# Splat and wavelet convolution kernel: input in three pieces, row profiles in PSUM, a first tile normalised by three engines, a reordered middle, and results shared with GpSimd

### What does this kernel compute?

```python
x = x + _L0_conv_ref(_gn(x), sigma_x, sigma_y, opacity)
x = x + _L1_conv_ref(_gn(x), dw_w, dw_b, pw_w, pw_b, cv_w, cv_b)

# L0: each 48 x 48 patch is a sum of 2304 gaussian kernels, one for each pixel
z = -0.5 * (xx2 / sx2 + yy2 / sy2)
kernel = jnp.exp(z) / (2.0 * jnp.pi * jnp.sqrt(sx2 * sy2))
kernel = kernel / kernel.max(axis=(1, 2), keepdims=True)
kt = _grid_sample_translate(kp, tx, ty)               # kp: kernel padded to 48 x 48
out = jnp.einsum('bpc,phw->bchw', colors * opacity, kt)
out = jnp.clip(out, 0.0, 1.0)

# L1: Haar transform, depthwise 3x3, pointwise, full 3x3, GELU, inverse Haar transform
t = sub.reshape(B, C4, H // 2, W // 2)                # 4 subbands of 48 x 48, C4 = 128
t = _conv2d(t, dw_w, dw_b, groups=C4, pad=1)
t = _conv2d(t, pw_w, pw_b, groups=1, pad=0)
t = _conv2d(t, cv_w, cv_b, groups=1, pad=1)
t = jax.nn.gelu(t, approximate=False)
return _haar_idwt(ll2, ch2, cv2, cd2)
```

### Which lines change?

It makes these edits at once. The second half of the first pixels comes as 1536 and then 768 pixels with a semaphore of its own, and its statistics are taken in two steps. The profile terms `ey` and `gy` lie in PSUM. Tile 0 is normalised in thirds by VectorE, ScalarE and GpSimd, and its first splats are issued between its transposes. The subbands of tile 2 are sent ahead of the second moments. In the middle, ScalarE starts `depth_hi(0)` ahead of the last two clips, and takes the first GELU between two groups of squares; TensorE waits for fewer clips ahead of the convolutions; VectorE does `residual(2, 1)` behind `depth_lo(0)` and `gelu_bias`. At the end GpSimd makes the results of images 0 and 1, VectorE those of images 2 and 3.

```diff
+        LAST = 2 * SP - 2 * STATS
-        ey = prof[:, 0:EY].rearrange("p (j a h) -> p j a h", j=NJ, a=NA)
-        gy = gprof[:, 0:CH * NRW].rearrange("p (j a h) -> p j a h", j=NJ, a=NA)
+        ey = psum[:, 2 * 512:2 * 512 + EY].rearrange("p (j a h) -> p j a h", j=NJ, a=NA)
+        gy = psum[:, 4 * 512:4 * 512 + CH * NRW].rearrange("p (j a h) -> p j a h", j=NJ, a=NA)
...
+        FIRST_TURNS = {1: 3, 4: 4}
-        HI_AFTER = {2: [(0, 0)], 3: [(0, 1), (0, 2)], 4: [(0, 3)], 5: [(0, 4)],
+        HI_AFTER = {0: [(0, 0)], 1: [(0, 1)], 2: [(0, 2)], 4: [(0, 3)], 6: [(0, 4)],
-        LO_AFTER = {5: [(0, 0), (0, 1), (0, 2)], 6: [(0, 3)], 7: [(0, 4)],
+        LO_AFTER = {2: [(0, 0)], 3: [(0, 1)], 4: [(0, 2)], 6: [(0, 3)], 8: [(0, 4)],
+        POOL_RESULTS = 2
+        NORM = PATCH // 3
...
+        def columns_back(eng, b):
+            kb = piece(k1[b % 2], b)
+            k2b = k2[:, 0:4 * quarter(b) * PATCH].rearrange("p (x n) -> p x n", x=2)
+            for dc, op in enumerate((ALU.add, ALU.subtract)):
+                ins = eng.tensor_tensor(k2b[:, dc].rearrange("p (h r w) -> p r h w", r=2, w=PATCH),
+                                        kb[:, 0:4:2].rearrange("p r (h w) -> p r h w", w=PATCH),
+                                        kb[:, 1:4:2].rearrange("p r (h w) -> p r h w", w=PATCH), op)
+            return ins
...
@@ sync
-            for n in range(2):
+            for at, to, part_in in ((0, SP, x_in[0]), (SP, LAST, x_in[1]), (LAST, 2 * SP, x_last)):
...
             subbands(1)
+            subbands(2)
             moments(1)
-            subbands(2)
             subbands(3)
@@ gpsimd
-                out_, in_ = norm_tile(q, 0, 0, HALF)
+                out_, in_ = norm_tile(q, 0, *((0, HALF) if q else (2 * NORM, 3 * NORM)))
...
+            def result(b):
+                pool.wait_ge(k1_done, b + 1)
+                if b == 0:
+                    pool.wait_ge(tpad_left, B)
+                    pool.wait_ge(tpad_right, B)
+                else:
+                    pool.wait_ge(res_done, b)
+                link(columns_back(pool, b))
+                link(pool.tensor_scalar(k2, k2, 0.5, None, ALU.mult))
+                pool.wait_ge(x1_in[b], 64)
+                for dc in range(2):
+                    xv = r_sb[:, b % 2, :].rearrange("p (h w) -> p h w", w=W)[:, :, dc:W:2]
+                    k2b = k2[:, SUB * dc:SUB * (dc + 1)].rearrange("p (h w) -> p h w", w=PATCH)
+                    ins = pool.tensor_tensor(xv, k2b, xv, ALU.add)
+                ins.then_inc(res_done, 1)
...
-            first_sums(0)
-            for b in range(1, B - 1):
+            for b in range(POOL_RESULTS):
                 first_sums(b)
+                result(b)
+            first_sums(2)
@@ scalar
-                out_, in_ = norm_tile(q, t, 0 if t else HALF, PATCH)
+                out_, in_ = norm_tile(q, t, *((0, PATCH) if t else (HALF, PATCH) if q else (NORM, 2 * NORM)))
...
-            for g in range(1, NG):
-                clip_low(3, g)
+            clip_low(3, 1)
+            clip_low(3, 2)
             depth_hi(0)
+            clip_low(3, 3)
+            clip_low(3, 4)
             tap0(1)
             squares(2, 0)
+            gelu_back(0, range(1))
             squares(2, 1)
-            gelu_back(0, range(1))
@@ tensor
-            for m in range(TB):
+            for m in range(3):
                 turn(0, m)
             for t in range(TILES):
                 for n in range(CH):
                     splat(t, n)
+                    if t == 0 and n in FIRST_TURNS:
+                        turn(0, FIRST_TURNS[n])
...
-            pe.wait_ge(relu_done, TILES * NG)
+            pe.wait_ge(relu_done, TILES * NG - 2)
@@ vector
-            link(records(0, SP, 2 * SP, (SP - ACT_STATS) // STATS))
+            records(0, SP, LAST, (SP - ACT_STATS) // STATS)
+            dve.wait_ge(x_last, 32 * PB)
+            link(records(0, LAST, 2 * SP, (LAST - ACT_STATS) // STATS))
...
                 kernel(n)
+                if n == 0:
+                    dve.wait_ge(scale1, 1)
+                    out_, in_ = norm_tile(0, 0, 0, NORM)
+                    dve.tensor_scalar(out_, in_, gn1[:, 1:2], gn1[:, 2:3], ALU.mult, ALU.add).then_inc(xh_dve, 1)
...
-            residual(2, 1)
             for g in range(ND):
                 depth_lo(0, g)
             gelu_bias()
+            residual(2, 1)
...
-            result(0)
-            for b in range(1, B):
-                result(b)
+            for b in range(POOL_RESULTS, B):
+                last_sums(b)
```

More of the change, by code:

```diff
@@ L242, in splat_wavelet_kernel @@
         x_in = [sem(f"x_in{n}") for n in range(3)]
+        x_last = sem("x_last")
         w_in = sem("w_in")
@@ L252, in splat_wavelet_kernel @@
         var1, scale1, xh_pool, xh_act = sem("var1"), sem("scale1"), sem("xh_pool"), sem("xh_act")
+        xh_dve = sem("xh_dve")
         prod_done, kt_hi_done, kt_lo_done = sem("prod_done"), sem("kt_hi_done"), sem("kt_lo_done")
@@ L412, in _ @@
                         p0 = 64 * b + 32 * half
-                        sp.dma_start(x_sb[p0:p0 + 32, 0, SP * n:SP * (n + 1)],
-                                     xv[b, half, :, SP * n:SP * (n + 1)]).then_inc(x_in[n], 16)
+                        sp.dma_start(x_sb[p0:p0 + 32, 0, at:to], xv[b, half, :, at:to]).then_inc(part_in, 16)
             for b in range(PB):
@@ L848, in turn @@
                 at = TB * t + m
-                if m == 0:
+                if t == 0:
+                    if m == 0:
+                        pe.wait_ge(xh_dve, 1)
+                    if m == 1:
+                        pe.wait_ge(xh_act, 1)
+                    if m == 3:
+                        pe.wait_ge(xh_pool, 1)
+                elif m == 0:
                     pe.wait_ge(xh_act if t % 2 else xh_pool, t + 1 if t % 2 else t // 2 + 1)
-                if t % 2 == 0 and m == LOWER_TURN:
+                if t == 2 and m == LOWER_TURN:
                     pe.wait_ge(xh_act, t + 1)
@@ L1136, in finish_depth, with last_sums @@
                         depth_lo(b, g - 2)
-            def result(b):
+            def last_sums(b):
                 kb = piece(k1[b % 2], b)
[L1141 to L1146, removed]
+                dve.wait_ge(yp_in[b], 64)
+                dve.wait_ge(res_done, b - 1)
+                yb = piece(yp[b % 2], b)
+                if b == B - 1:
+                    dve.tensor_tensor(kb[:, 0:2], yb[:, 0:4:2], yb[:, 1:4:2], ALU.add)
+                link(dve.tensor_tensor(kb[:, 2:4], yb[:, 0:4:2], yb[:, 1:4:2], ALU.subtract))
                 if b < B - 1:
                     dve.wait_ge(k1_done, b + 1)
[L1149 to L1158, removed]
+                dve.wait_ge(res_done, b)
+                ins = columns_back(dve, b)
                 link(ins)
                 dve.wait_ge(x1_in[b], 64)
+                k2b = k2[:, 0:4 * quarter(b) * PATCH].rearrange("p (x n) -> p x n", x=2)
                 xr = r_sb[:, b % 2, 0:4 * quarter(b) * PATCH].rearrange("p (h w) -> p h w", w=W)
```

### What did one profiled run look like?

One profiled execution on the slowest core, in us unless ns is written; L12 is line 12 of the kernel. 1 busy time (PEld: TensorE's weight loads), 2 busy tenths in 40 slices (PEclk: granted clock), 3 DMA queues, 4 the chain that ended last, 5 costly groups with the idle time before them and its releaser, 6 DMA issues.

```text
span 256.2 us, 3452 instructions
## 1 busy us (share of the span) xinstructions
PE 206.8 (81%) x1349; PEld 128.1 (50%) x1349; DVE 210.7 (82%) x264; ACT 108.6 (42%) x179; POOL 88.5 (35%) x70
## 2 busy tenths in 40 slices
PE   1003899799999999991993994999999999999920
PEld 1002678478878888780441442444454445444500
DVE  2599878994699659999999776799889999993842
ACT  2516897314886293315069513832173125111100
POOL 0847999915500340005949121460000700210000
PEclk9999999999999999997698899799999999999995
DMA  7999300000050720000000499988322221869697
GB/s 190 226 229 188 101 3 0 0 9 4 4 188 12 135 54 0 3 0 1 0 0 3 62 197 235 232 201 127 69 47 49 46 46 38 140 180 210 184 240 209
DMA packets 12996, 24.73 MB, mean 97 GB/s; under 512 B 6690, under 2 KB 7732, under 8 KB 11828
## 3 DMA queue, kind: packets, MB, share of 16 engines
q1 hardware_dynamic: 9716, 19.58, 34.4%
q10 hardware_dynamic: 3264, 4.93, 8.6%
HBM read 6.16 MB, written 4.72 MB: 42 GB/s over the span
## 4 chain that ended last, share of the span: by engine, by line
DVE 39%; PE 21%; DMA 10%; ACT 10%; POOL 8%; SPq 7%; issue 3%; ACTq 1%; DVEq 0%; POOLq 0%
PE psum L936 16%; DVE psum L1107 9%; DVE acc L1107 9%; POOL kt L539 7%; DVE xt_u L1128 6%; DMA out_dram<-r_sb 4%; PE psum L879 3%; ACT cst L686 3%; DMA x_sb<-in_x_dram 3%; SPq L470 2%; SPq L454 2%; DMA ht<-hp 2%; DVE x_sb L1029 2%; DVE small L984 1%; DVE r_sb L1164 1%
## 5 line engine op out<-in xcount | busy, mean ns | idle before, releaser
L936 PE MATMUL psum<-xt_u,cv_t 128*128 128x470 f16 (+5 forms) x540 | 112.5, 367 | 13.2 <-DVE xt_u L1128 9.2
L936 PEld LDWEIGHTS psum<-xt_u,cv_t 128*128 128x128 f16 x540 | 52.1, 100 | 64.2 <-issue 15.0
L879 PE MATMUL psum<-kt,xt_u 128*128 128x280 f16 (+14 forms) x648 | 75.6, 274 | 1.9 <-POOL kt L539 1.8
L1107 DVE SCALAR_TENSOR_TENSOR psum<-xh_t,dwc,psum 128x2304 f32<-128x2304 f32 (+2 forms) x45 | 66.3, 1499 | 2.3 <-ACT psum L713 1.5
L879 PEld LDWEIGHTS psum<-kt,xt_u 128*128 128x128 f16 x648 | 59.1, 99 | 16.4 <-POOL kt L539 2.6
L733 ACT ACTIVATE kt<-psum,small 128x480 f32<-128x480 f32 (+1 forms) x20 | 14.7, 734 | 61.3 <-PE psum L936 61.3
L1107 DVE SCALAR_TENSOR_TENSOR acc<-xh_t,dwc,acc 128x2304 f32<-128x2304 f32 (+2 forms) x15 | 22.4, 1533 | 4.2 <-ACT acc L713 4.0
L671 ACT ACTIVATE r_sb<-psum,small 128x480 f32<-128x480 f32 (+1 forms) x20 | 12.0, 638 | 28.1 <-PE psum L879 28.1
L582 POOL TENSOR_TENSOR hp<-kt 128x1152 f32<-128x1152 f32 x3 | 7.9, 2636 | 46.4 <-DMA kt<-kt 46.4
L857 PE MATMUL psum<-cst,xh_t 128*128 128x128 f32 x72 | 13.3, 314 | 4.8 <-POOL xh_t L532 3.5
L1164 DVE SCALAR_TENSOR_TENSOR r_sb<-ht,r_sb 128x1152 f32<-128x1152 f32 (+1 forms) x8 | 9.3, 1206 | 8.4 <-DMA r_sb<-x_sb 8.3
(11 more groups left out here) (126 smaller groups left out, 205.4 us busy)
## 6 DMA issues: line engine op xcount, KB each, us to landing
ht<-hp SPq DMA_DIRECT2D x16, 288.0 KB, 5.9
kt<-kt ACTq DMA_DIRECT2D x12, 288.0 KB, 4.5
r_sb<-x_sb SPq DMA_DIRECT2D x12, 288.0 KB, 6.3
out_dram<-r_sb SPq DMA_DIRECT2D x12, 288.0 KB, 4.8
x_sb<-in_x_dram SPq DMA_DIRECT2D x8, 288.0 KB, 7.7
x_sb<-in_x_dram SPq DMA_DIRECT2D x4, 576.0 KB, 16.3
cvw<-in_L_conv_cv_w_dram SPq DMA_DIRECT2D x1, 576.0 KB, 19.0
x_sb<-x_sb SPq DMA_DIRECT2D x2, 288.0 KB, 5.0
```

The lines of the kernel that those rows point to most:

```text
L879: last = pe.matmul(o[:, lo - r0:hi - r0, c0:c1], xt[:, xs, t % 2, n, :], src[:, lo - ROWS[a][0]:hi - ROWS[a][0], :], start=(first and (xs, ...
L936: last = pe.matmul(o[:, h0 - r0:h1 - r0, c0:c1], cv_t[:, ws, t, :], u[:, b % 2, us, h0 + dr:h1 + dr, c0 + dc:c1 + dc], start=(t == TAP_ORD ...
L1107: return dve.scalar_tensor_tensor(rows, tap_in(b, t)[:, g0:g1], tap_w(t), rows, ALU.mult, ALU.add)
```

### What were the times without the change?

| | before |
|---|---|
| median of 3 runs | 258.3 us |
| the profiled execution's own time | 257.98 us |
| its span | 256.2 us |
| TensorE busy | 206.8 us (81%) |
| VectorE busy | 210.7 us (82%) |
| ScalarE busy | 108.6 us (42%) |
| GpSimd busy | 88.5 us (35%) |

### What happened to the run time?

Run time went down by 4.7%.

| | before | after |
|---|---|---|
| median | 258.93 us (4 runs, 256.62 to 260.24) | 247.13 us (4 runs, 244.67 to 247.27) |
| ratio to before | | 0.953, 95% interval 0.944 to 0.962 |
| span of the profiled execution | 256.2 us | 245.4 us |
| splats done (start of the matmul behind them) | 115.83 us | 114.24 us |
| second image's convolution starts | 160.13 us | 154.79 us |

What follows compares the result with a forecast made beforehand. The prediction took VectorE to lead behind the first splats and TensorE's convolutions from about 160 us. Its terms, 2 + 5 + 4 = 11 us saved, gave 247.0 us, range 242.0 to 252.0.

Steps and rivals of the forecast that it cites:

- The start: Up to the first GroupNorm scale: profiles in PSUM and statistics begun on part of the second half save about 2 us.
- The middle: From 118 us: six subtractions freed from GpSimd's sums; 5 us kept for the start of the second image's convolution.
- The reserve for the moments: Before the second convolution: 8 us less subtraction time counted as only 5 us, as the moments' issue stands behind subbands(2).
- The end: Behind the last convolution: GpSimd's first two results free buffers early; last result and its stores about 4 us earlier.
- The other side: GpSimd's 26 us of result work stretches VectorE's taps, VectorE falls behind TensorE: 262 us; slower by over 1% given 0.02.

### Why the prediction of 247.0 us was right, and where two of its terms were not

**Main cause.** The change takes 10.8 us off the profiled span in two places. In the middle, six subtractions on VectorE (float32 and float16 operands, both in SBUF) took 11.57 us because GpSimd made sums from SBUF at the same time; with the residual that releases those sums behind them they take 2.89 us. This line moved alone makes the kernel before 6.5 us faster (251.79 us), and a wait that only holds GpSimd back makes it 8.5 us faster (250.42 us), so it is GpSimd's work beside them and not VectorE's order. At the end, GpSimd makes the first two images' results while TensorE still convolves, so the buffers, the reloads and the last stores come early: from the last convolution to the end it is 6.7 us instead of 13.0. With these results on VectorE again it is 13.5 us, and the kernel takes 252.36 us.

**How the slow subtractions look.** In the kernel before the first and the last of the six took 0.55 us, which is what each takes alone. The four between took 2.46 to 2.98 us, and each of them ended 0.4 us after one of GpSimd's four sums had ended (GpSimd at 121.21, 124.11, 126.49 and 128.87 us, VectorE at 121.63, 124.53, 126.91 and 129.29). So each of these four short operations waited until a GpSimd operation was over. The Trainium skill's page "SBUF — State Buffer", section "Who interferes with whom", says that a VectorE instruction with two SBUF inputs contends with a GpSimd instruction that reads SBUF, and calls the port pair that the two engines share an exclusive lock. The trace agrees, with 0.55 us alone and 2.46 us or more beside the sums.

**The start, forecast 2 us: 1.6 us.** The first scale came 2.9 us earlier: the row products are quick from PSUM (0.70 instead of 1.83 us for 522 elements), and the statistics of the second half followed at 13.43 instead of 16.30 us. By the chain of waits their pixels had landed at 13.40 us, when VectorE's row products ended too, so a still quicker VectorE would gain nothing more here. The splats ended only 1.6 us earlier, since GpSimd's 18 remainders take 28.2 to 28.4 us wherever they start: the first started 2.8 us earlier, and 1.1 us of that went to waits for ScalarE, which now copies the first pixels sooner, between the kernels (1.35 us of waits, 0.24 before). Normalising a third of the pixels on GpSimd in place of half gave nothing (1.39 us for 768, 1.30 before for 1152). Over four kernels with the new start and four with the old one the splats ended 1.4 to 2.4 us earlier, 1.8 in the mean, so this term was close to its 2 us. With the whole start put back the kernel took 248.49 us, 1.4 us more, a difference that the spread of the runs does not rule out as noise.

**The middle, forecast 5 us: 3.8 us at the start of the second convolution, 2.9 us at the end of the last.** That the subtractions would take some 8 us less held (8.7 us), and so did the reason. Less of it reached VectorE: its next taps start 7.8 us earlier, but 1.6 of these come from the start, so the middle gave 6.2. The other 2.4 us went to a residual of tile 3, which now meets the sums in place of the subtractions and took 3.98 instead of 1.55 us. The forecast left that cost out. The reserve for the moments was too small as well. Sent behind the subbands of tile 2, they let VectorE go on only 3.3 us earlier than before, the start's share included, after a wait of 7.12 us. With the moments ahead of the subbands that wait is gone and the kernel takes 242.0 us: this edit of the change costs 5.1 us. It is also why the residual put back ahead of the subtractions costs the changed kernel only 3.1 us, where moved alone it gave the kernel before 6.5.

The second convolution started 5.3 us earlier, 2.0 us more than VectorE's operations on the moments, because in the kernel before something else held it. The chain of the kernel before (start us, us, engine, tile, line):

```profile
152.83 3.85 PE psum L936 x24
156.70 0.68 ACT kt L733
158.00 0.50 ACT xt_u L724
158.53 0.56 DVE xt_u L1128
```

TensorE's first image led there from 139 us, and not only from about 160 us as the prediction has it. VectorE stood idle for 1.90 us ahead of 158.53 us, until ScalarE had done the GELU of the first image's last group and the high part of the second. TensorE had to be done earlier for any gain of this size, and it was, by 13 us (143.57 instead of 156.66). Most of that is the moved line's: alone in the kernel before, it made TensorE end the first image at 145.86 us, since the subtractions are TensorE's inputs. What lay beyond that need bought nothing, and TensorE waited 11.22 us for VectorE. Behind that wait its granted clock was 0.52 (nearly the lower level, 1.2 GHz) from 154 to 160 us, against 0.72 from 160 to 166 us before, and the second image's first group took 8.6 instead of 7.8 us.

**The end, forecast 4 us: 6.3 us.** The mechanism was right and the size too small. It was sized by the last result (VectorE's wait of 3.60 us for a reload) and its stores. In the kernel before, SyncE was also busy with eight stores of results until 252.2 us, and its share of the very last stores came behind them. Now the last result is done at 237.6 us, before TensorE has finished, and the end is set by the matmuls of the lower half, their additions on VectorE and their stores, which two queues issue side by side from 240.14 us.

**The sum.** 2 + 5 + 4 = 11 us stands against 10.8 in the spans, and 247.0 against 247.13 us. That the total is closer than its parts is luck: the first two terms were 2.5 us too large (7 against 4.5 at the end of the convolutions), the last 2.3 us too small, and the errors cancelled.

**The other side, 262 us.** It supposed that some 26 us of result work on GpSimd would stretch VectorE's taps as the sums stretched the subtractions. The work was 33 us, more than supposed, and did not stretch them: the last image's twelve taps from 186.43 us take 20.53 us, exactly as from 190.94 us before, though GpSimd worked beside them from 194.38 us on almost without a pause, against 5.2 us in all before. The twelve of the third image take 20.53 us as well, and with the first two results on VectorE again both runs of twelve still take 20.53 us. They have one tensor in SBUF (and one scalar per partition) and one in PSUM. The same section of the Trainium skill's page "SBUF — State Buffer" says that a VectorE instruction with at most one SBUF input, outside the modes that use both ports, does not contend with GpSimd; the trace agrees, with 20.53 us every time.

### What carries over to other kernels?

When a run of short VectorE operations has a mean several times that of its own form elsewhere, look at what GpSimd does beside it before looking at the operations: here holding GpSimd back for 3 us, with no other edit, gained 8.5 us. Move VectorE operations with two SBUF operands out of GpSimd's stretches, and give GpSimd work to do beside those with an operand in PSUM. Look too at what comes into the stretch in their place (here a residual that lost 2.4 us). And when a path becomes shorter, see what it meets next: a small transfer behind a large one in a queue's order took back 5 us.

### What did the runs show of the hardware that was not expected?

- The time that a short operation loses does not follow its size: one on two elements took 1.72 us beside GpSimd's sums, and 0.16 us without them; subtractions of 384 elements lost 1.9 to 2.4 us.
- The loss goes both ways. GpSimd's first two sums took 3.48 and 3.95 us beside VectorE's residuals, 2.63 us each without; and one residual took 3.98 instead of 1.55 us. This is a new cost of the moved line, smaller than the old one.
- On GpSimd itself, the multiplication of 2304 elements by 0.5 in place took 6.06 us, 2.6 ns for each element, while its multiply-and-add with a scale and a bias per partition took 1.35 us for 1152, 1.2 ns for each. Why is not shown; here it lay off the critical path.
- Four issues for the moments took 2.49 us when they came first and 5.31 us right behind four larger ones. The order alone does not make them slow: in the changed kernel with the residual put back ahead of the subtractions they stand behind the same four issues, but 9 us after the last of these, and took 2.49 us again.
